# Softmax row sums from products with standing ones and a turned copy, in a fused feed-forward and attention kernel

**Trace summary.** How to read it: one execution, slowest core, us unless ns; L and a number is a source line. 1 busy time by engine, 2 the same in 40 slices (tenths; PEclk the granted TensorE clock), 3 DMA queues, 4 the chain that set the end, 5 groups by cost and what they waited for, 6 DMA issues and landing times.

```text
span 1085.0 us, 20633 instructions
## 1 busy us (share of the span) xinstructions
PE 998.1 (92%) x7614; PEld 607.2 (56%) x7614; DVE 748.3 (69%) x1257; ACT 569.4 (52%) x849; POOL 676.1 (62%) x579
## 2 busy tenths in 40 slices
PE   4886699999999999989999999999999999998868
PEld 3675455555655565465545654656465546554447
DVE  9658767667766776758676867676678676774374
ACT  6635444664476446544655366535654564445553
POOL 1001256696679666957786778668767876685700
PEclk9995789999999899999999999999999999898899
DMA  8020000000000000000000000000000000000221
GB/s 256 2 79 1 0 2 1 2 1 2 2 2 1 1 1 1 2 2 1 1 1 2 2 1 1 3 2 1 1 1 2 1 1 2 1 2 1 73 84 40
DMA packets 11520, 15.62 MB, mean 14 GB/s; under 512 B 2624, under 2 KB 7968, under 8 KB 11168
## 3 DMA queue, kind: packets, MB, share of 16 engines
q1 hardware_dynamic: 11424, 14.29, 4.4%
HBM read 13.24 MB, written 1.05 MB: 13 GB/s over the span
## 4 chain that ended last, share of the span: by engine, by line
PE 70%; DVE 13%; ACT 10%; issue 5%; POOL 2%; ACTq 0%; DVEq 0%; POOLq 0%
PE psum L900 22%; PE psum L880 21%; PE psum L816 8%; DVE row_max L1415 4%; PE psum L861 4%; ACT probs L1173 4%; ACT psum L1148 4%; PE psum L735 2%; PE psum L848 2%; PE psum L799 2%; PE psum L834 2%; POOL rowacc L583 1%; DVE psum L1400 1%; DVE rope_a L1395 1%; PE psum L760 1%
## 5 line engine op out<-in xcount | busy, mean ns | idle before, releaser
L583 POOL TENSOR_TENSOR rowacc<-probs,rowacc 128x1024 f32<-128x1024 f32 (+3 forms) x264 | 521.4, 1975 | 84.9 <-ACT probs L1173 61.0
L1173 ACT ACTIVATE probs<-psum 128x1024 f32<-128x1024 f32 (+1 forms) x320 | 282.5, 897 | 358.3 <-PE psum L900 352.5
L1415 DVE TENSOR_REDUCE row_max<-psum 128x2 f32<-128x1024 f32 (+2 forms) x320 | 331.5, 1062 | 152.8 <-PE psum L816 79.7
L880 PE MATMUL psum<-probs,latent 128*64 128x512 f32 (+3 forms) x1280 | 283.1, 566 | 0.6 <-POOL probs L566 0.6
L1148 ACT COPY psum<-psum 32x512 f32<-32x512 f32 x256 | 141.4, 552 | 27.8 <-PE psum L799 21.8
L583 POOL TENSOR_TENSOR rowacc<-probs 128x1024 f32<-128x1024 f32 x24 | 57.1, 2379 | 155.7 <-ACT probs L1173 155.7
L880 PEld LDWEIGHTS psum<-probs,latent 128*64 128x64 f32 x1280 | 81.7, 143 | 128.6 <-issue 116.7
L900 PE MATMUL psum<-q_hi,k_even 64*128 64x512 f32 (+3 forms) x640 | 127.8, 401 | 10.3 <-ACT probs L1173 4.1
L900 PE MATMUL psum<-q_hi,k_odd 64*128 64x512 f32 (+3 forms) x640 | 127.5, 400 | 9.1 <-issue 3.1
L900 PE MATMUL psum<-shift_rows,ones 64*128 64x512 f32 (+3 forms) x640 | 119.5, 369 | 0.0
L1395 DVE TENSOR_TENSOR rope_a<-psum,cos_sb 128x512 f32<-128x512 f32 x64 | 44.0, 688 | 70.2 <-ACT psum L1148 68.5
(11 more groups left out here) (124 smaller groups left out, 1178.6 us busy)
## 6 DMA issues: line engine op xcount, KB each, us to landing
f_sb<-in_L_ffn_f_dram SPq DMA_DIRECT2D x2, 2048.0 KB, 9.6
x_sb<-in_L_attn_x_dram SPq DMA_DIRECT2D x4, 256.0 KB, 3.7
cos_sb<-in_rope_cos_dram SPq DMA_DIRECT2D x4, 256.0 KB, 4.7
sin_sb<-in_rope_sin_dram SPq DMA_DIRECT2D x4, 256.0 KB, 5.4
out_dram<-x_sb SPq DMA_DIRECT2D x4, 256.0 KB, 2.3
interT<-in_L_attn_wq_dram SPq DMA_DIRECT2D x1, 512.0 KB, 5.0
interT<-in_L_attn_wo_dram SPq DMA_DIRECT2D x1, 512.0 KB, 4.7
interT<-in_L_attn_w_k_up_dram SPq DMA_DIRECT2D x1, 256.0 KB, 5.8
```

What stands on the lines that cost most here:

```text
L583: nc.gpsimd.tensor_tensor(acc, slot[:, :, q0:512], before, ALU.add).then_inc(acc_done, 1)
L880: last = nc.tensor.matmul(psum[64 * h:64 * h + 64, 6, q0:512], latent[:, i, :], probs[:, (UNIT_START[b] + i) % SLOTS, h, q0:512], start=i ...
L1173: nc.scalar.activation(probs[:, (UNIT_START[b] + i) % SLOTS, :, q0:512], psum[:, 2 * duo:2 * duo + 2, q0:512], ACT.Exp, scale=DH ** -0.5). ...
L1415: nc.vector.reduce_max(row_max[:, :, tt, blk % 2, c:c + 1], psum[:, 2 * turn:2 * turn + 2, 0:n], AX_X).then_inc(duo_free[turn], 1)
```

**Starting point.**

| | us |
|---|---|
| median of 3 runs | 1085.27 |
| lowest, highest | 1079.7, 1090.65 |
| profiled execution, its own time | 1086.68 |
| its span | 1085.0 |
| TensorE (PE) matmul busy | 998.1 (92%) |
| TensorE weight load (PEld) busy | 607.2 (56%) |
| VectorE (DVE) busy | 748.3 (69%) |
| ScalarE (ACT) busy | 569.4 (52%) |
| GpSimd (POOL) busy | 676.1 (62%) |
| PE's share of the chain that ended last | 70% |
| mean granted TensorE clock, share of full | 0.943 |

**Reference program.**

```python
x = x + 0.5 * ffn(layernorm(x))            # experts chosen in groups of 32 tokens
# attention on layernorm(x)
q = x @ wq.T                               # 16 heads of 64, rotary positions
kv_latent = x @ w_kv_down.T                # 2048 x 64
k, v = kv_latent @ w_k_up.T, kv_latent @ w_v_up.T
scores = rope(q) @ rope(k).T / sqrt(64) + causal
probs = exp(scores - rowmax) / rowsum      # softmax
x = x + (probs @ v) @ wo.T
x = x + 0.5 * ffn(layernorm(x))
```

**Change tried.** Before, each unit had eight products (2 heads x 4 tiles of 128 queries), in which a 128 x 128 tile of `rowacc` was the stationary side and one column of ones the moving side; the sums landed with queries on partitions, eight columns of bank 7. Now 64 columns of ones are stationary and the 512 queries of one head of `rowacc` move past them, one product for each head; the sums land along the free axis, in 64 equal rows for each head. ScalarE copies rows 0 to 64 of bank 7 to `sums` (row 0 is head 0, row 64 is head 1). Behind the output products TensorE turns `sums` by four transposes, back into bank 7, and VectorE's reciprocal, now inside the task outproj, reads columns 0 and 64 of each. `PLAN`, `EARLY` and `OPENING` hold other orders of the same tasks, and the cost that `lay_out_duos` gives a rowsum goes from 2.0 to 1.0. `EARLY` and `OPENING` are left out of the diff below.

```diff
--- before
+++ after
 PLAN = [
 
-    [("max 2 0 0", "shift 1"), ("max 2 0 2", ""), ("max 2 1 0", ""), ("rowsum, max 2 2 0", "max 2 0 1, outproj")],
-
-    [("proj 3 0", "split 3 0, proj 3 1, rowsum"), ("", "split 3 1"), ("", ""), ("max 2 3 2", ""), ("", "max 2 2 2"),
-     ("max 2 1 2, max 2 3 0, max 2 1 1, max 2 2 1", "max 2 3 1"), ("", "colmax 2"),
-     ("max 3 3 3, out_weights", "max 3 0 0, shift 2, max 3 3 1, outproj")],
-
-    [("max 3 3 2, rowsum", "max 3 2 0, weights 0"), ("", "max 3 0 3"), ("max 3 1 1", ""),
-     ("max 3 1 0, max 3 0 1", "max 3 1 3, max 3 1 2"), ("", "outproj"), ("", "max 3 2 1"), ("", "max 3 0 2"),
-     ("max 3 3 0, max 3 2 3", "max 3 2 2"), ("", ""), ("proj 0 0", "colmax 3, shift 3"), ("", ""), ("", "")],
-
-    [("proj 0 1", "split 0 0"), ("", "split 0 1"), ("rowsum, outproj", "proj 1 0"),
-     ("max 0 0 0, proj 1 1", "split 1 0, max 0 1 0"), ("", "split 1 1"), ("", ""), ("max 0 3 0", ""),
-     ("proj 2 0", "max 1 1 1, split 2 0"), ("proj 2 1", ""), ("", ""), ("", ""), ("split 2 1", "max 1 0 0"),
-     ("max 0 2 0", "colmax 0"), ("max 1 1 0, max 1 2 0", "max 1 0 1, max 1 3 0"), ("shift 0, max 1 2 1", ""),
-     ("max 1 3 1", "colmax 1")],
+    [("max 2 0 2, max 2 0 1, shift 1, max 2 1 0", ""), ("max 2 3 2", ""), ("rowsum, max 2 0 0", ""),
+     ("outproj, proj 3 0", "split 3 0")],
+
+    [("", ""), ("", "proj 3 1, max 2 2 0"), ("", "split 3 1"), ("", "out_weights, max 2 1 2"), ("", "max 2 2 2"),
+     ("max 2 3 0, max 2 2 1, max 2 1 1", "max 2 3 1"), ("max 3 3 2", "colmax 2"),
+     ("max 3 0 1, rowsum", "max 3 0 3, outproj, shift 2, max 3 0 0")],
+
+    [("max 3 2 0", "rowsum"), ("max 3 2 1, max 3 3 3", "max 3 3 1"), ("", ""), ("max 3 1 0, weights 0", ""),
+     ("", "max 3 1 2, outproj"), ("max 3 1 1", "max 3 1 3"), ("max 3 0 2", ""), ("max 3 2 3", "max 3 3 0"),
+     ("max 3 2 2, proj 0 0, colmax 3", ""), ("shift 3", ""), ("", ""), ("", "")],
+
+    [("proj 0 1, split 0 0, split 0 1", ""), ("", "rowsum"), ("outproj", "proj 1 0"),
+     ("max 0 0 0", "proj 1 1, split 1 0, max 0 1 0"), ("", ""), ("", "split 1 1"), ("proj 2 0, max 0 3 0", ""),
+     ("", "max 1 1 1"), ("split 2 0", "proj 2 1"), ("", "split 2 1"), ("", ""), ("", "max 1 2 1"),
+     ("max 1 0 1, max 0 2 0", "colmax 0"), ("max 1 0 0, max 1 3 0", "max 1 2 0"),
+     ("max 1 3 1, shift 0, max 1 1 0", ""), ("colmax 1", "")],
 ]
...
 def plan_pair():
@@ -192,7 +193,7 @@
                 if duo is not None:
                     free[duo] = dve + 0.1
             elif t[0] == "rowsum":
-                pe += 2.0
+                pe += 1.0
             elif t[0] == "shift":
                 pe, act = pe + 0.6, act + 1.2
     return duo_of_place
@@ -346,7 +347,7 @@
         causal_bf = sb("causal_bf", [P, P], BF16)
         half_ident = sb("half_ident", [P, 2, P], BF16)
         half_causal = sb("half_causal", [P, 2, P], BF16)
-        ones_col = sb("ones_col", [P, 1])
+        ones_cols = sb("ones_cols", [P, 64])
         zero_col = sb("zero_col", [P, 1])
         own_rows = sb("own_rows", [P, NS])
         tie_sb = sb("tie_sb", [P, GT])
@@ -409,7 +410,8 @@
             probs = ab("probs", [P, SLOTS, 2, 512])
             latent = ab("latent", [P, NT, LAT])
             rowacc = ab("rowacc", [P, 2, 2, 512])
-            rinv = ab("rinv", [P, 8])
+            rinv = ab("rinv", [P, 2, TPC])
+            sums = ab("sums", [SHIFT_ROWS, 512])
             o_sb = ab("o_sb", [P, 2, 512])
             row_max = ab("row_max", [P, 2, TPC, 2, NC])
             max_col = ab("max_col", [P, TPC, SHIFT_ROWS])
@@ -448,10 +450,10 @@
             sem, ["latent_mm", "latent_ready", "w_hi_ready", "w_lo_ready", "xT_hi_ready", "xT_lo_ready"])
         duo_full = sem("duo_full")
         duo_free = [sem(f"duo_free{duo}") for duo in range(DUOS)]
-        (max_ready, shift_mm, shift_ready, scores_ready, pv_done, acc_done, o_ready, rowsum_mm, rinv_ready,
+        (max_ready, shift_mm, shift_ready, scores_ready, pv_done, acc_done, o_ready, rowsum_mm, rinv_ready, sums_ready, sums_turned,
          out_added, w_out_ready, turned_ready, cos_part, sin_part, roped, hi_ready) = map(sem, [
              "max_ready", "shift_mm", "shift_ready", "scores_ready", "pv_done", "acc_done", "o_ready",
-             "rowsum_mm", "rinv_ready", "out_added", "w_out_ready", "turned_ready", "cos_part", "sin_part", "roped", "hi_ready"])
+             "rowsum_mm", "rinv_ready", "sums_ready", "sums_turned", "out_added", "w_out_ready", "turned_ready", "cos_part", "sin_part", "roped", "hi_ready"])
         WQK_DMAS = 2
         def after_exp(eng, p, b, i):
 
@@ -511,7 +513,7 @@
             nc.gpsimd.memset(ident[:, :], 0.0).then_inc(pool_const, 1)
             nc.gpsimd.memset(ident_bf[:, :], 0.0).then_inc(pool_const, 1)
             nc.gpsimd.memset(causal_bf[:, :], 0.0).then_inc(pool_const, 1)
-            nc.gpsimd.memset(ones_col[:, :], 1.0).then_inc(pool_const, 1)
+            nc.gpsimd.memset(ones_cols[:, :], 1.0).then_inc(pool_const, 1)
             nc.gpsimd.memset(zero_col[:, :], 0.0).then_inc(pool_const, 1)
             pool.wait_ge(pool_const, 5)
             for m, one in ((ident, 1.0), (ident_bf, 1.0)):
@@ -849,6 +851,7 @@
                                                     o_sb[rows, (b + 1) % 2, P * tt:P * tt + P],
                                                     w_out[rows, :], start=True, stop=True, tile_position=(64 * h, 0))
                     last.then_inc(duo_full, 1)
+                    turn_sums(4 * p + b - 1)
 
             def row_sums(accs, b, shifts_read, sums_read):
 
@@ -857,11 +860,17 @@
                 wait(pe, shift_ready, shifts_read)
                 wait(pe, rinv_ready, sums_read)
                 for h in range(2):
-                    for tt in range(TPC):
-                        last = nc.tensor.matmul(psum[:, 7, TPC * h + tt:TPC * h + tt + 1],
-                                                rowacc[:, b % 2, h, P * tt:P * tt + P], ones_col[:, :],
-                                                start=True, stop=True)
+                    last = nc.tensor.matmul(psum[64 * h:64 * h + 64, 7, :], ones_cols[:, :], rowacc[:, b % 2, h, :],
+                                            start=True, stop=True, tile_position=(0, 64 * h))
                 last.then_inc(rowsum_mm, 1)
+
+            def turn_sums(unit):
+
+                pe.wait_ge(sums_ready, unit + 1)
+                for tt in range(TPC):
+                    last = nc.tensor.transpose(psum[:, 7, P * tt:P * tt + SHIFT_ROWS], sums[:, P * tt:P * tt + P],
+                                               ident[0:SHIFT_ROWS, 0:SHIFT_ROWS])
+                last.then_inc(sums_turned, 1)
 
             def pv(p, b, i):
 
@@ -1146,6 +1155,8 @@
                     for to in range(0, P, 32):
                         of = to + 32 if to % 64 == 0 else to - 32
                         nc.scalar.copy(psum[to:to + 32, bank + 1, :], psum[of:of + 32, bank, :]).then_inc(turned_ready, 1)
+                elif t[0] == "rowsum":
+                    copy_sums(4 * p + b - 1)
                 elif t[0] == "shift":
                     u = 4 * (p + 1 if for_next(t, b) else p) + t[1]
                     act.wait_ge(shift_mm, u + 1)
@@ -1155,6 +1166,12 @@
                         row = 64 * h
                         nc.scalar.mul(shift_rows[row:row + 1, 512 * t[1]:512 * t[1] + 512],
                                       psum[row:row + 1, 7, :], -1.0).then_inc(shift_ready, 1)
+
+            def copy_sums(unit):
+
+                act.wait_ge(rowsum_mm, unit + 1)
+                wait(act, sums_turned, unit)
+                nc.scalar.copy(sums[:, :], psum[0:SHIFT_ROWS, 7, :]).then_inc(sums_ready, 1)
 
             def copy_out(u, parity, pvs):
 
@@ -1213,7 +1230,9 @@
                 pair_steps(p, False, False)
             pair_steps(PAIRS - 1, False, True)
             copy_out(4 * PAIRS - 1, 1, STEPS * PAIRS)
-            copy_dispatched(1, range(0, 4, 2))
+            copy_dispatched(1, range(0, 2, 2))
+            copy_sums(4 * PAIRS - 1)
+            copy_dispatched(1, range(2, 4, 2))
             high_parts_xn(1, 2)
             copy_dispatched(1, range(4, 6, 2))
             roots(2, 3)
@@ -1422,19 +1441,18 @@
                     wait(dve, shift_mm, 4 * pair + t[1])
                     nc.vector.reduce_max(max_col[:, :, 0:65:64].rearrange("p t h -> p h t"),
                                          row_max[:, :, :, t[1] % 2, 0:t[1] + 1], AX_X).then_inc(max_ready, 1)
-                elif t[0] == "rowsum":
+                elif t[0] == "outproj":
+
                     before = 4 * p + b - 1
-                    dve.wait_ge(rowsum_mm, before + 1)
+                    blk = (b - 1) % NC
+                    turn = duo_of(at, p)
+                    dve.wait_ge(sums_turned, before + 1)
                     if not (isinstance(p, int) and p == 0 and b == 1):
                         last, in_pair = (outproj_of(b - 2), p) if b > 0 else (outproj_of(2), p - 1)
```

(37 more changed lines are left out.)

**Effect.** Faster: a run takes 1.2% less time than it did.

The changed kernel took 1070.36 us (median of 3 runs, 1070.30 to 1072.30) against 1085.27 us before: 14.9 us less, ratio 0.9875, 95% interval 0.9835 to 0.9915. The profiled execution took 1072.30 us, its span was 1070.6 us.

What follows compares the result with a forecast made beforehand. The prediction took TensorE to bound the kernel where the change acts, so work leaving its queue shortens the loop nearly one for one. 1085.3 less 12 plus 1 gave 1074 us, range 1062 to 1088.

Steps and rivals of the forecast that it cites:

- What the change removes and adds on TensorE, 12 us: Row sums, each of 32 units: 1.95 us removed, 0.97 and 0.6 us added; 0.38 us a unit less, 12 us in all.
- The new orders, taken as zero: Task orders reach at most the roughly 4 us a pair in which TensorE idles; taken as zero, several us either way.
- the copy of the sums: ScalarE's 65x512 copy: near 0.58 us each, 19 us in all, off the path with over 50 us spare a pair.
- The way to slower that was named: Turn waits for ScalarE's copy, duo and bank 7 free late: 0.8 us a unit, about 1098 us; slower by over 1%: 0.12.
- the forecast charge of 1 to 3 us: Reciprocal behind the transposes, ahead of the additions: output duo held about 0.8 us longer, charged 1 to 3 us.
- The 6.0 us of waits for the exponentials: TensorE's waits at L900, listed among its small present waits for VectorE, beside 2.4 us for the additions at L816.
- -12 and +1: Whole kernel: 12 us less from TensorE's row-sum work, 1 us more for the longer-held duo, from 1085.3 to 1074 us.

**Why the prediction was right in the sum and wrong in its reasons.**

The main cause of the 14.9 us is TensorE's clock, and the prediction did not speak of it. It forecast 1074 us with a range of 1062 to 1088; the kernel took 1070.36 us. In a pair of heads without a fall of the clock the changed kernel takes 108.0 us where the kernel before takes 108.5 us, which is 4 us over the eight pairs; the full clock that it no longer gives up is 20.2 us (29.0 less 8.8 us, each the sum of 1 less the granted clock over windows of one us from 150 to 1000 us). Together that is more than the gain; part of it goes back in idle time, 2.9 us of it where the instruction loop turns around (6.0 against 3.1 us in two places), and where all the rest stands wasn't separated. The steps one by one:

- **What the prediction left out: the clock.** It took each one-column product as a cost in time only, about one weight load. Behind half of the blocks of such products the granted clock fell from 2.4 to 1.2 GHz, and what came next ran at half speed; a fall gave up 1.7 us of full clock, the longest 5.1 us. Over 150 to 1000 us the kernel before gave up 29.0 us, the changed one 8.8 us. With 64 columns of ones in place of one in the kernel before, and the same weight loads, order and block length (63.5 us against 62.9 us in all), the clock given up fell to 6.8 us and the time from 1085.30 to 1065.04 us. That is all of the measured gain and 5 us more, with no shorter row sum and no new order. The mean granted clock of 0.943 stood in the table of before, and a stretch of 0.96 stood in the windows that the prediction used. It read one block's timeline, at 500 us, behind which the clock happened to stay at 1.00.
- **What the change removes and adds on TensorE, 12 us.** The terms held: 62.9 us became 51.4 us, 11.5 us less, with 1.08 us for the two new products (0.97 forecast) and 0.46 us for the turn (0.6 forecast). The prediction took all of it for gain. Issuing the new products twice showed that about 0.85 of such time reaches the end, near 10 us. From the kernel with the new orders and 64 moving columns to the changed kernel a pair without a fall goes from 109.2 to 108.0 us, 9.6 us over eight pairs. In the whole time about 5 us are left of it (1075.25 us against 1070.36 and 1068.88 us); the clock given up rises there from 3.4 to 8.8 us, which is of the size of the difference.
- **The new orders, taken as zero.** They weren't. With 64 moving columns, where most of the falls are gone, they cost 10 us (1065.04 to 1075.25 us); with one-column products 28 us (1084.47 to 1112.07 us), of which the clock is 12 (29.0 to 40.9 us given up). The prediction saw in TensorE's idle time only what the orders could win; in fact they added to it: with 64 moving columns it is 90.0 us over the span with the old orders and 97.4 us with the new ones (86.9 us in the kernel before, 105.6 us in the changed kernel). Its "several us either way" was too small a size.
- **But the new row sums need other orders than the old ones.** With the old orders and one forced swap (shift 2 behind outproj, since the sums hold bank 7) they took 1106.43 us. There the copy of the sums, which the prediction put off the path, stands on ScalarE ahead of an exponential that TensorE waits for: 2.25 us at a place where the kernel before waits 1.09 us. The waits for exponentials from 200 to 1000 us are 27.6 us against 11.5 us in the changed kernel, and the clock given up is 20.5 us. The waits that hang on bank 7 are the same in both: 3.3 us for the reciprocal and 6.5 us for the shift rows.
- **The way to slower that was named** (the turn waits for the copy, the duo and bank 7 come free late) is there in part. Bank 7 comes free late: 3.3 us of waits for the reciprocal in seven places of the changed kernel. The duo comes free late: TensorE waits 8.2 us for the additions in seven places, against 3.0 us in the same places with the new orders and 64 moving columns. These two, 3.3 + 5.2 = 8.5 us, are more than the forecast charge of 1 to 3 us, though not all of them lengthen the kernel, as the pairs above show. The 6.5 us of waits for the shift rows are no part of this: they stand with the new orders and the old kind of row sum too. The 6.0 us of waits for the exponentials, which the prediction counted among those for VectorE, are waits for ScalarE. And the turn never waits for the copy in the changed kernel; with the old orders it did once, for 5.43 us.

Put together, step by step: -20 us for the clock (64 moving columns in the kernel before), +10 us for the new orders, about -5 us from there to the changed kernel: -15 us. The forecast had -12 and +1. Size and sign came out by terms that cancel, which is luck, and not by the stated reason. The split holds for this order of the steps; by another way, new row sums first, it is +22 us and then -38 us, so the parts act on each other. How much of the orders' cost is their own and how much comes from the duo that each task is given wasn't separated. The duos follow from the orders and from the cost that `lay_out_duos` gives a row sum: with the new orders, 20 of the 92 steps and tasks in the table of duos get another at a cost of 1.0 than at 2.0, even with the duos renamed to match best. So the kernels with the new orders and the old kind of row sum, which kept 2.0, differ from the changed kernel in this too. And why one block has a fall behind it and the next has none stays open.

**What to carry to other kernels.**

A TensorE that counts as busy all the time can still lose its clock: look at the granted clock in windows of one us around products with few moving columns, and price such a block by what runs behind it. Where weight loads set the pace anyway, widening the moving side costs next to nothing (63.5 against 62.9 us here); 64 columns for one, a three-line edit, gave 20 us, at least as much as the redesign. A change that comes with new orders is several changes: each alone was 2 to 3% slower here, and only both together were faster. And a small copy on an engine with time to spare is off the path only where nothing behind it in that engine's order is waited for.

**What the runs showed of the hardware that was not expected.**

- Sixteen records of one-column products in 1.95 us, with PE busy in every us, were followed by a stretch at half clock in 15 of 30 cases, 29.0 us of full clock in all; with 64 columns, in the same time, 22.2 us of this went, and three stretches were left, all but one of them near the end of attention.
- Clock given up turned into time nearly one for one: 22.2 us of clock and 20.3 us of time with the old orders, 37.5 and 36.8 us with the new ones.
- In the changed kernel two of the five falls come behind idle times of 2.76 and 3.28 us where the instruction loop turns around, three behind the output products, the turn and the waits ahead of unit 2, where TensorE is idle for 0.48 and 0.93 us. There are seven such places ahead of unit 2 from 200 to 1000 us, so the same idle times came without a fall four times.
